# Adding an attention mask on VectorE instead of TensorE, and a later place for a small ScalarE step

**Trace summary.** One profiled execution on the slowest core, in us unless ns is written; L12 is line 12 of the kernel. 1 busy time (PEld: TensorE's weight loads), 2 busy tenths in 40 slices (PEclk: granted clock), 3 DMA queues, 4 the chain that ended last, 5 costly groups with the idle time before them and its releaser, 6 DMA issues.

```text
span 1459.3 us, 20429 instructions; the slowest of 8 cores (1455.5 to 1459.3 us)
## 1 busy us (share of the span) xinstructions
PE 1412.3 (97%) x7274; PEld 670.7 (46%) x7274; DVE 647.6 (44%) x1168; ACT 394.0 (27%) x659; POOL 33.3 (2%) x47
## 2 busy tenths in 40 slices
PE   4899999999999999999999999999999999999997
PEld 2345545554554455444444444444444444444443
DVE  2164554555454345245246246246245245245245
ACT  2234334333433333312302301301301301301310
POOL 2000000000000010000000000000000000000000
PEclk9999999999999999999999999999999999999998
DMA  8994443434333535513012012012012102102102
GB/s 144 196 209 111 112 110 90 108 76 113 87 80 66 123 92 189 181 66 105 5 65 95 15 62 89 23 56 85 34 43 95 36 31 107 37 23 87 37 16 86
DMA packets 51137, 123.58 MB, mean 85 GB/s; under 512 B 3680, under 2 KB 18144, under 8 KB 50016
## 3 DMA queue, kind: packets, MB, share of 16 engines
q1 hardware_dynamic: 32944, 84.54, 17.1%
q0 software_dynamic: 18096, 37.75, 14.6%
HBM read 113.89 MB, written 46.14 MB: 110 GB/s over the span
## 4 chain that ended last, share of the span: by engine, by line
PE 93%; DMA 4%; DVE 1%; issue 1%; POOL 0%; ACT 0%; SPq 0%; DVEq 0%; ACTq 0%; POOLq 0%
PE pD L287 30%; PE pO L391 15%; PE pS L391 15%; PE pD L269 13%; PE pD L278 8%; PE pD L296 8%; DMA wq<-w_qkv 3%; PE pS L323 1%; PE pS L320 1%; PE pT L334 1%; PE pO L345 1%; PE pT L308 1%; DMA xs<-x 1%; POOL wq L784 0%; DVE acc L671 0%
## 5 line engine op out<-in xcount | busy, mean ns | idle before, releaser
L414 ACT ACTIVATE hrl<-pD 128x512 bf16<-128x512 f32 x256 | 153.1, 598 | 348.8 <-PE pD L287 340.9
L612 DVE TENSOR_TENSOR hsb<-hrl 128x512 bf16<-128x512 bf16 x256 | 108.3, 425 | 297.1 <-ACT hrl L414 297.0
L269 PE MATMUL pD<-xnT,wq 128*128 128x512 bf16 x1024 | 228.6, 382 | 4.6 <-DMA wq<-w_qkv 3.3
L287 PE MATMUL pD<-xnc,fcA 128*128 128x512 bf16 x1024 | 223.1, 379 | 0.0
L287 PE MATMUL pD<-xnc,fcB 128*128 128x512 bf16 x1024 | 222.3, 379 | 0.0
L269 PEld LDWEIGHTS pD<-xnT,wq 128*128 128x128 bf16 x1024 | 100.6, 98 | 127.8 <-issue 10.3
L287 PEld LDWEIGHTS pD<-xnc,fcB 128*128 128x128 bf16 x1024 | 100.0, 98 | 121.0
L287 PEld LDWEIGHTS pD<-xnc,fcA 128*128 128x128 bf16 x1024 | 100.1, 98 | 119.5
L278 PE MATMUL pD<-wq,xnT 128*128 128x512 bf16 x528 | 122.5, 386 | 7.0 <-DMA wq<-w_qkv 7.0
L496 ACT ACTIVATE gsb<-acc 128x1024 bf16<-128x1024 bf16 x32 | 33.8, 1056 | 336.6 <-DVE acc L671 336.5
L605 DVE SCALAR_TENSOR_TENSOR stt<-bo,pD 128x512 bf16<-128x512 f32 x60 | 41.2, 687 | 169.2 <-PE pD L296 169.2
(11 more groups left out here) (63 smaller groups left out, 872.8 us busy)
## 6 DMA issues: line engine op xcount, KB each, us to landing
xi<-x SPq DMA_DIRECT2D x32, 512.0 KB, 4.5
out<-xi SPq DMA_DIRECT2D x32, 512.0 KB, 3.0
xt<-x SPq DMA_DIRECT2D x24, 512.0 KB, 3.7
xn_sc<-xnT SPq DMA_DIRECT2D x8, 1024.0 KB, 6.3
st_sc<-stt SPq DMA_DIRECT2D x32, 256.0 KB, 2.5
wpr_sc<-w_projT POOLq DMA_DIRECT2D x16, 512.0 KB, 5.9
xnc<-xn_sc SPq DMA_DIRECT2D x8, 1024.0 KB, 7.1
sti<-st_sc SPq DMA_DIRECT2D x32, 256.0 KB, 4.7
```

Source lines behind the costliest of these rows:

```text
L269: mm = E.matmul(bank[:], A["wq"][:, base: base + 128], xnT[:, kc, c0: c0 + 512], start=(kc == 0), stop=(kc == 7))
L287: mm = E.matmul(bank[:], A["fcA" if part < 16 else "fcB"][:, w0: w0 + 128], A["xnc"][:, x0: x0 + 512], start=(kc == 0), stop=(kc == 7))
L414: E.activation(dst, pD[n % 3][:], AF.Relu if kind == "fc" else AF.Copy).then_inc(a_d, 1)
L612: E.tensor_tensor(A["hsb"][:, c0: c0 + 512], hr, hr, ALU.mult).then_inc(v_h, 1)
```

**Old kernel.**

- median of 3 runs: 1460.74 us
- the profiled execution's own time: 1460.96 us
- its span on the slowest core: 1459.3 us
- TensorE busy (matmul): 1412.3 us, 97%
- VectorE busy: 647.6 us, 44%
- ScalarE busy: 394.0 us, 27%
- DMA, mean over the span: 85 GB/s
- chain that ended last: TensorE, DMA, VectorE, issue: 93%, 4%, 1%, 1%
- granted TensorE clock, mean: 0.994 to 0.995 on all cores

**Reference program.**

```python
xn = layernorm(x)                         # x: (8, 4096, 1024)
qkv = xn @ w_qkv
starts = jnp.arange(0, L - 4 + 1, 2)      # windows of 4, stride 2
win = qkv[:, starts[:, None] + jnp.arange(4)]
q, k, v = jnp.split(win, 3, axis=-1)      # 8 heads of 128
dots = jnp.einsum('bnqhd,bnkhd->bnhqk', q, k) * C ** -0.5
o = jnp.einsum('bnhqk,bnkhd->bnqhd', softmax(dots), v)
s = scatter_add(o @ w_out + b_out)        # windows overlap by 2
h = jnp.square(relu(xn @ W_fc.T))
y = h @ W_proj.T                          # then 5 spike steps -> count / 5
out = x + s * silu(count / 5)
```

**Modification.** The two identity matmuls that wrote the mask `away` into pS ahead of the scores are gone; each head's score matmul now starts and ends its own accumulation. `compact`, on VectorE, first adds `away`, broadcast over the heads, to all of pS in place, waits for that, and then reduces. On ScalarE, `rstd(i + 10)` of a step is issued ahead of the sixth evacuation of the step's `BEFORE` groups, where it was ahead of the third.

```diff
--- before.py
+++ after.py
@@ -315,13 +315,9 @@
                 E.wait_ge(v_dup, i // 8)
             if i > 0:
                 E.wait_ge(v_sm, i)
-            for b in range(2):
-
-                E.matmul(pS[:, 512 * b: 512 * (b + 1)].rearrange("p (h j) -> p h j", h=4), eye,
-                         away.unsqueeze(1).broadcast_to([128, 4, 128]), start=True, stop=False)
-                for h in range(4 * b, 4 * b + 4):
-                    mm = E.matmul(pS[:, 128 * h: 128 * (h + 1)], qr[:, h, c0: c0 + 128], kr[:, h, c0: c0 + 128],
-                                  start=False, stop=(h % 4 == 3))
+            for h in range(NH):
+                mm = E.matmul(pS[:, 128 * h: 128 * (h + 1)], qr[:, h, c0: c0 + 128], kr[:, h, c0: c0 + 128],
+                              start=True, stop=True)
             mm.then_inc(p_s, 1)
 
         def turn_weights(i):
@@ -474,7 +470,7 @@
                 evacuate(BEFORE[i][0])
                 exps(i)
             for n, g in enumerate(BEFORE[i][0 if i in EARLY else 1:]):
-                if n == 1 and 0 < i and i + 10 < NT:
+                if n == 4 and 0 < i and i + 10 < NT:
                     rstd(i + 10)
                 evacuate(g)
             if i == 0:
@@ -553,6 +549,9 @@
         def compact(i):
 
             E.wait_ge(p_s, i + 1)
+            scored = pS[:].rearrange("p (h j) -> p h j", h=NH)
+            own(E.tensor_tensor(scored, scored, away.unsqueeze(1).broadcast_to([128, NH, 128]), ALU.add))
+            E.wait_ge(v_me, me[0])
             E.tensor_reduce(A["cc"][:].rearrange("p (h b) -> p h b", h=NH),
                             pS[:].rearrange("p (h a b) -> p h b a", h=NH, b=8),
                             AX.X, ALU.max).then_inc(v_sm, 1)
```

**Forecast.** TensorE was taken to bound the first stage, where the change acts. The terms 14.5 + 1.2 - 0.2 = 15.5 us less took 1460.7 to 1445.2 us; the prediction was 1445.5 us, range 1441 to 1452 us.

**Effect.** Change in run time: -0.89%.

The change took the kernel to 1447.27 us, median of four runs (1447.10 to 1448.70), from 1460.62 us (runs of 1460.50 and 1460.74). The ratio is 0.9911, with a 95% interval of 0.9898 to 0.9923: 0.9% faster. Left out everywhere is what was disturbed and took at least 22 us longer: two further runs of the kernel before (1515 and 1677 us) and, in the experiments, three of the ten runs with only the rstd moved and two cores of the single run without any mask, which set its time of 1472.36 us.

A forecast was written before the change was run, and what follows sets the result against it.

The forecast's parts named there:

- 66 of them over 33 steps are 14.5 us, all on the path: First stage, TensorE: two mask matmuls removed per step, each costing 0.22 us, so 14.5 us less over 33 steps.
- 0 to 0.2 us of new stall, once: VectorE's addition, 1.4 us per step, fits the 4.6 us slack before weights pw are read; only step 28, slack 1.5, stalls.
- The 1.25 us go away: Step 1: TensorE's 1.25 us stand, from the rstd ahead of the third evacuation, vanishes with the rstd behind the fifth.
- The fear on the other side: Attention steps: an addition of 5.5 us, from PSUM write-back, overruns the slack by 1.0 us in each of 33 steps: 1478 us.
- The second stage: The part of the kernel after the first stage: it has no part of the change and should keep its time.

**Why the time came out near the forecast, and which steps of the prediction failed.**

The main cause of the outcome is the one that was forecast. The identity matmuls that wrote the mask held TensorE for 0.43 us in each of the 33 attention steps, TensorE bounds nearly all of those steps, and without them a usual step lasts 15.60 us instead of 16.03 us. VectorE's addition puts its reduction back by 1.33 us per step and hides in the usual steps, because VectorE's result is wanted only later: with the addition done twice, steps 2 to 27 kept their lengths but for one that grew by 0.35 us. The new place of the rstd, two small ScalarE instructions that wait for VectorE's statistics, is a condition for the gain: with the addition but the rstd in its old place the kernel took 1472.45 us, slower than the 1461 us before, because ScalarE then waited for the later statistics with ready evacuations behind it.

The forecast was 1445.5 us and the kernel took 1447.27 us, within the range of 1441 to 1452 us; the gain was forecast at 15.5 us in the steps and was 13.6 us. Three steps of the prediction failed, each in its size and not in its direction: that all 66 mask matmuls lie on the path (14.5 us forecast, 12.3 us measured), that the addition finds a tight place in step 28 alone (0.2 us forecast, 1.4 us measured), and that moving the rstd is worth only the 1.25 us wait that one core showed (2.7 us measured). The first two lost 3.4 us and the third gave back 1.5 us, so that the sum came out only 1.9 us off is in part luck. By kernels that differ in one part each, in us of the stretch of the 33 attention steps:

```
term                     forecast   measured
mask matmuls removed     -14.5      -12.3   (503.34 with only the rstd moved, 491.05 with no mask at all)
rstd moved                -1.2       -2.7   (506.08 before, 503.34 with only the rstd moved)
addition on VectorE       +0.2       +1.4   (491.05 with no mask at all, 492.48 after)
sum                      -15.5      -13.6
```

The stretches are from the first score matmul to the last attention product. The two middle ones are those of the cores whose clock stayed up in step 1.

**"66 of them over 33 steps are 14.5 us, all on the path": too much by 2.2 us.** TensorE was indeed not idle around the mask matmuls, but in five steps they stood where it would have had to wait anyway. In step 0 and in steps 4, 12 and 20 the group behind the scores reads a tile of xnT that VectorE has only just begun to copy (0.68 us, beginning as the scores begin). The mask matmuls had been filling that time. After the change, step 4 in the timeline:

```profile
142.30 0.68 DVE L540 COPY xnT<-pT 128x1024 bf16<-128x1024 bf16 x1
142.32 0.61 PE L319 MATMUL pS<-kr,qr 128*128 128x128 bf16 x8
...
143.13 3.18 PE L278 MATMUL pD<-wq,xnT 128*128 128x512 bf16 x14 [0.20 <-DVE xnT L540]
```

These steps gained 0.07 us instead of 0.43 us, step 0 nothing, and they did just the same with the addition left out, so it is the removal and not VectorE's new load. That is 3 x 0.36 + 0.43 = 1.5 us. Step 1 is the fifth, and 0.43 us more: where the clock stayed up it lasts 14.40 us with the masks and without, if the rstd is moved and there is no addition. Without the masks TensorE stands 0.42 us in it for an evacuation by ScalarE, where with them it stood 0.12 us. The remaining 0.2 us is that the two mask matmuls of a step take 0.434 us and not 0.44 us, and rounding.

**"0 to 0.2 us of new stall, once": too little by 1.2 us.** The slack between the weights pw, which VectorE completes, and TensorE's first read of them was read in a middle step and in step 28, and there the reading held: step 28 lost 0.09 us. Step 1 was not checked for it. In it VectorE comes to the scores late, because it is still at the statistics, the norm and the copies of other tiles: the addition starts 4.6 us after the first score matmul and not 0.7 us as in a middle step. Every later thing in VectorE's order, and the exponentials on ScalarE with the evacuations behind them, moves by the addition's full length. Step 1 after, in the timeline:

```profile
95.38 0.61 PE L319 MATMUL pS<-kr,qr 128*128 128x128 bf16 x8
...
100.02 1.22 DVE L553 TENSOR_TENSOR pS<-pS,cb 128x1024 f32<-128x1024 f32 x1
...
103.84 0.31 ACT L426 ACTIVATE ce<-cw 128x128 f32<-128x128 f32 x1 [2.86 <-DVE cw L568]
104.06 0.58 ACT L410 ACTIVATE vr<-pD 128x512 bf16<-128x512 f32 x1
...
104.78 3.61 PE L269 MATMUL pD<-xnT,wq 128*128 128x512 bf16 x16 [1.76 <-ACT vr L410]
```

The evacuation that waits behind the exponentials ends at 104.64 us and TensorE stood 1.76 us for it. Without the addition the step lasts 14.40 us, with it 15.73 us.

**"The 1.25 us go away": true, and too small by 1.5 us.** The 1.25 us are TensorE's wait in step 1 for an evacuation that stood behind the rstd. They were read on the slowest core, and on it the wait is smaller than what the rstd cost. In step 1 of the kernel before, six of the eight cores had TensorE at the lower clock, granted at 0.50 of full, for three to four microseconds (0.77 of full on the mean of the step's first 7.5 us), and two had it at the full clock all through. The six stood 1.25 us for the evacuation behind the rstd, the two 2.65 us. One of the two, core 3, in the timeline of TensorE in the kernel before:

```profile
96.35 5.63 PE L269 MATMUL pD<-xnT,wq 128*128 128x512 bf16 x24
104.62 1.67 PE L269 MATMUL pD<-xnT,wq 128*128 128x512 bf16 x7 [2.65 <-ACT qr L414]
```

Yet step 1 lasted 17.03 to 17.14 us on all eight: VectorE and ScalarE set its end, and the slower matmuls only ate idle time. With the rstd moved alone the step took 14.40 us on the cores whose clock stayed up, 2.7 us less, and 15.72 us on those where it fell, 1.4 us less. In step 1 the statistics are late even for the new place: after the change ScalarE still stood 0.73 us for them there, without holding up TensorE's dense groups.

The fear on the other side, an addition with its write-back far dearer than the reduction, did not come about: it took 1.23 us against the reduction's 1.23 us. The second stage kept its 872.8 us.

**What to carry to other kernels.**

Before counting the whole length of a removed instruction as gain, ask what the instructions behind it wait for: a matmul on a busy engine can be filling a wait that is not in the profile because of it, and here in five of 33 steps nearly all of the share was lost in this way. Read the slack of an added delay in every kind of step, the first ones above all, since the steady step does not show where an engine is behind. And read a wait on more than one core: what it costs can be more than what one core shows. When work is added ahead of a result that an in-order engine waits for, move that wait behind the work that is ready: here, with the addition in place, that one line was worth 25 us.

**What the runs showed of the hardware.**

The addition reads and writes PSUM in float32 and costs the same as a reduction that only reads it: 1.230 us on the mean of 33, against 1.225 us, for 1024 elements on each of 128 partitions. A product of the same 1024 elements in bfloat16 from SBUF took 0.693 us. The Trainium skill's page "VectorE: DVE Perf Modes", section "Why PSUM operands drop a tier", says that a float32 operand in PSUM holds VectorE to its 1x mode, so the addition should be no faster than the reduction; the two durations agree with it.

TensorE's clock behind the same pause of 1.97 us ahead of attention step 1 is not the same from core to core in one run. With only the rstd moved it stayed at 2.4 GHz on five cores and fell to 1.2 GHz for a while on three, which cost these 1.33 us. In the kernel before it fell on six of eight and cost nothing, since other engines set the end of that step; in the kernel after it fell on four of eight, and the step lasted 15.64 to 15.74 us on all. Where it fell it was granted at 0.50 of full, and in these kernels the fall cost time only where TensorE had no long wait ahead of it. With the addition done twice, the clock stayed up behind that pause on seven cores and fell behind a later one of 3.10 us, where sixteen matmuls took 5.30 us instead of 3.61 us; on the eighth it fell behind the first pause, the later one was 1.56 us, and it stayed up behind that. The Trainium skill's page "TensorE: Matmul & The Clock Gate", section "What's actually happening", says that the number of slow matmuls at a kernel's start varies from run to run; in these traces a fall in the middle of a kernel comes on some cores of one run and not on others; of the start they say nothing here.
